# Plain attention: parts of q and k stored once, stacks put together by the loads in two sets of seven per batch, bias added by GpSimd in the attention

## The edit

The DRAM tensor of the stacks holds 6 parts a batch instead of 12, each once: high, middle, low of q, then low, middle, high of k. The projection lays its parts out in that order, so that one DMA stores them all: a batch's stores go from six DMAs to two in the plain and cosine projections (with v), from three to one for the queries and from four to two for the keys. The attention puts the stacks together when it loads: each stack half in three DMAs (three parts, two, one), for both units of a batch at once. With v that is two sets of seven DMAs a batch, where it was five DMAs a unit. All fourteen count on one semaphore per batch, so TensorE waits for a whole batch. Three batches (42 DMAs) are loaded ahead of the first maxima, where it was five units (25 DMAs). This holds for all three attentions. The bias add of GpSimd moves from the plain and cosine projections into the two plain attentions, once a batch, and VectorE's residual add waits for it.

```diff
         rest = sb("rest", [P, 2, NQ, T])
-        parts = sb("parts", [P, RING, NQ, 3, T], bf16)
+        parts = sb("parts", [P, RING, 3 * NQ, T], bf16)
         if has_v:
             v_ready, v_taken = sem("v_ready"), sem("v_taken")
+        def part(u, i):
+            if keys:
+                return parts[:, u, 2 - i:3 - i, :]
+            return parts[:, u, i:6 - i:5 - 2 * i, :] if NQ == 2 else parts[:, u, i:i + 1, :]
         turn = [ps(f"turn{u}", [P, 512]) for u in range(2)]
...
-        Q_COPIES = ((0, 3, 0, True), (3, 2, 1, True))
-        COPIES = (Q_COPIES + ((5, 1, 2, False),) if queries else
-                  ((6, 3, 0, False), (9, 2, 0, False), (11, 1, 0, False)) if keys else
-                  Q_COPIES + ((5, 4, 2, False), (9, 2, 3, False), (11, 1, 3, False)))
-        STORES = len(COPIES) + has_v
+        FIRST_PART = 3 if keys else 0
+        STORES = 1 + has_v
         ordered = sem("ordered")
...
                 sp.wait_ge(low, b + 1)
-                all_parts = parts[:, u, :, :, :].rearrange("p n k t -> p (n k) t")
-                for row, count, part, repeated in COPIES:
-                    dst = m.qk_dram[bass.ds(b, 1), row:row + count, :, :, :, :]\
-                        .rearrange("o r d x p t -> (o d x p) r t")
-                    some = (all_parts[:, part:part + 1, :].broadcast_to([P, count, T]) if repeated else
-                            all_parts[:, part:part + count, :])
-                    sp.dma_start(dst, some).then_inc(stored[u], 16)
+                dst = m.qk_dram[bass.ds(b, 1), FIRST_PART:FIRST_PART + 3 * NQ, :, :, :, :]\
+                    .rearrange("o r d x p t -> (o d x p) r t")
+                sp.dma_start(dst, parts[:, u, :, :]).then_inc(stored[u], 16)
...
-            def add_bias(j, u):
-                pool.wait_ge(normed, (j * RING + u) * TT + TT)
-                two = m.x[:, bass.ds(j * (RING * TT) + u * TT, TT), :]
-                bias = (m.out_bias if plain else m.proj_bias)[:, :]
-                nc.gpsimd.tensor_tensor(two, two, bias.unsqueeze(1).broadcast_to([P, TT, D]), ALU.add)
             def lowest(j, u):
                 pool.wait_ge(middle, b + 1)
-                nc.gpsimd.tensor_tensor(parts[:, u, :, 2, :], rest[:, u % 2, :, :], parts[:, u, :, 1, :],
+                nc.gpsimd.tensor_tensor(part(u, 2), rest[:, u % 2, :, :], part(u, 1),
                                         ALU.subtract).then_inc(low, 1)
                     run(rotated, j, u, 0)
-                else:
-                    run(add_bias, j, u, 0)
                 run(lowest, j, u, -LAG)
...
                     dve.wait_ge(low, b - 1)
-                nc.vector.tensor_tensor(rest[:, u % 2, :, :], qk[:, u, :, :], parts[:, u, :, 0, :],
+                nc.vector.tensor_tensor(rest[:, u % 2, :, :], qk[:, u, :, :], part(u, 0),
                                         ALU.subtract).then_inc(left, 1)
...
                     act.wait_ge(stored[u], j * (STORES * 16))
-                nc.scalar.activation(parts[:, u, :, 0, :], qk[:, u, :, :], ACT.Copy).then_inc(high, 1)
+                nc.scalar.activation(part(u, 0), qk[:, u, :, :], ACT.Copy).then_inc(high, 1)
                 act.wait_ge(left, j * RING + u + 1)
-                nc.scalar.activation(parts[:, u, :, 1, :], rest[:, u % 2, :, :], ACT.Copy).then_inc(middle, 1)
+                nc.scalar.activation(part(u, 1), rest[:, u % 2, :, :], ACT.Copy).then_inc(middle, 1)
...
     BATCHES = RING // 2
-    LEAD = 5
     QUAD = 4
...
         w_in = sem("w_in")
-        stack_in = [sem(f"stack_in{k}") for k in range(RING)]
+        stack_in = [sem(f"stack_in{g}") for g in range(BATCHES)]
         mrow_in = [sem(f"mrow_in{k}") for k in range(RING)]
...
         proj_ready, added = sem("proj_ready"), sem("added")
-        masked = sem("masked")
-        STACK_DMAS, MROW_DMAS = 5, 2
+        masked, biased = sem("masked"), sem("biased")
+        bias = None if causal else m.out_bias if m.serial == 1 else m.proj_bias
+        PIECES = ((qst, 0, 0, 3), (qst, 0, 3, 2), (qst, 0, 5, 1), (kst, 3, 0, 3), (kst, 4, 3, 2), (kst, 5, 5, 1))
+        STACK_DMAS, MROW_DMAS = 2 * len(PIECES) + 2, 2
         clears = m.serial == 1
...
-            def load(j, k):
-                b, p0 = j * BATCHES + k // 2, UP * (k % 2)
-                for x in range(2):
-                    for st, r0 in ((qst, 0), (kst, 6)):
-                        rows = m.qk_dram[bass.ds(b, 1), r0:r0 + 6, :, x, p0:p0 + UP, :]\
-                            .rearrange("o r d p t -> (o r d) p t")
-                        sp.dma_start(st[HALF * x:HALF * x + ROWS, k, :, :], rows).then_inc(stack_in[k], 16)
-                h0 = (H // 2) * (k % 2)
+            def load(j, k, x):
+                b, g = j * BATCHES + k // 2, k // 2
+                for st, part, row, count in PIECES:
+                    src = m.qk_dram[bass.ds(b, 1), part:part + count, :, x, :, :].rearrange("o r d p t -> (o r d) (p t)")
+                    r0 = HALF * x + row * HD
+                    sp.dma_start(st[r0:r0 + count * HD, k:k + 2, :, :].rearrange("c k p t -> c (k p t)"), src)\
+                        .then_inc(stack_in[g], 16)
+                h0 = (H // 2) * x
                 v = m.v_dram[bass.ds(b, 1), :, :, h0 * VW:(h0 + H // 2) * VW].rearrange("o p t c -> (o p) t c")
-                sp.dma_start(vst[:, k, :, :, :].rearrange("p t h c -> p t (h c)"), v).then_inc(stack_in[k], 16)
+                sp.dma_start(vst[:, k + x, :, :, :].rearrange("p t h c -> p t (h c)"), v).then_inc(stack_in[g], 16)
...
-            for k in range(LEAD):
-                load(0, k)
+            for k in range(0, 6, 2):
+                load(0, k, 0)
+                load(0, k, 1)
             bring_max(0, 0)
                     bring_max(j + (k + 1) // RING, (k + 1) % RING)
-                if has_unit(j, k, LEAD):
-                    if past(s - 2):
-                        sp.wait_ge(pv_done, s * 2 - 4)
-                    load(j + (k + LEAD) // RING, (k + LEAD) % RING)
+                if k % 2 and has_unit(j, k, 5):
+                    if past(s - 1):
+                        sp.wait_ge(pv_done, s * 2 - 2)
+                    load(j + (k + 5) // RING, (k + 5) % RING, 0)
+                if k % 2 == 0 and past(s) and has_unit(j, k, 4):
+                    load(j + (k + 4) // RING, (k + 4) % RING, 1)
                 if clears and k % 4 == 3:
...
                 if p == 0:
-                    pe.wait_ge(stack_in[k], (j + 1) * (STACK_DMAS * 16))
+                    pe.wait_ge(stack_in[k // 2], (j + 1) * (STACK_DMAS * 16))
                 place = max_ring[max_place(k, p)]
...
                 dve.wait_ge(proj_ready, b + 1)
+                if bias is not None:
+                    dve.wait_ge(biased, b + 1)
                 x = resid[:, bass.ds(b * TT, TT), :]
...
+            def add_bias(j, k):
+                x = resid[:, bass.ds((j * BATCHES + k // 2) * TT, TT), :]
+                nc.gpsimd.tensor_tensor(x, x, bias[:, :].unsqueeze(1).broadcast_to([P, TT, D]), ALU.add).then_inc(biased, 1)
             def step(j, k):
                     split(j + (k + 1) // RING, (k + 1) % RING)
+                if bias is not None and k % 2 == 0 and has_unit(j, k, 0):
+                    add_bias(j, k)
                 if causal and has_unit(j, k, 0):
...
-        m.qk_dram = dram("qk_stacks", (B, 12, HD, 2, PAIRS, T), bf16)
+        m.qk_dram = dram("qk_stacks", (B, 6, HD, 2, PAIRS, T), bf16)
         m.v_dram = dram("v_rows", (B, P, TT, H * VW))
```

## The program it belongs to

```python
# layer 0, "plain" attention
x_h = x.reshape(b, t, h, d).transpose(0, 2, 1, 3)
xw = einsum('bhtd,hde->bhte', x_h, w_att_val)
att = softmax(einsum('bhte,bhse->bhts', xw, x_h) / sqrt(d))
o = einsum('bhts,bhsd->bhtd', att, (x @ wv_w.T + wv_b) by heads)
out = o.reshape(b, t, e) @ out_w.T + out_b
# layer 1, "cosine" attention
q, k = rms_norm(q, q_scale), rms_norm(k, k_scale)
out = (softmax(q @ k.T * hd ** -0.5) @ v) @ Wproj + bproj
# whole
x = x + L0_attn(layernorm(x), ...)
x = x + L0_ffn(layernorm(x), ...)     # causal latent attention, then 4 experts
x = x + L1_attn(layernorm(x), ...)
x = x + L1_ffn(layernorm(x), ...)     # 8 experts
```

## The kernel as it stood

| | us |
|---|---|
| time, median of 3 runs (2401.45 to 2403.6) | 2403.57 |
| the profiled execution's own time | 2402.34 |
| its span in the trace | 2400.5 |

### Its profile

One profiled execution on the slowest core, in us unless ns is written; L12 is line 12 of the kernel. 1 busy time (PEld: TensorE's weight loads), 2 busy tenths in 40 slices (PEclk: granted clock), 3 DMA queues, 4 the chain that ended last, 5 costly groups with the idle time before them and its releaser, 6 DMA issues. The chain is left out here.

```text
span 2400.5 us, 58412 instructions
## 1 busy us (share of the span) xinstructions
PE 1779.3 (74%) x18220; PEld 1165.8 (49%) x18220; DVE 1604.3 (67%) x3058; ACT 1335.4 (56%) x2447; POOL 791.3 (33%) x1492
## 2 busy tenths in 40 slices
PE   4749999995579688888854299366599999851897
PEld 2424444443457455555534288233244444451786
DVE  7549999987946477777743033599699999753232
ACT  3538888883323376777621044277588888820343
POOL 5510000002423355555536354233100000046354
PEclk9559999998955599999965599678799999955999
DMA  6863333322434422222202466466422222132441
GB/s 187 265 179 112 104 112 101 112 83 78 132 103 138 127 79 79 76 78 79 65 27 86 143 218 217 110 193 200 142 83 80 79 81 80 43 122 77 134 122 53
DMA packets 350459, 274.98 MB, mean 115 GB/s; under 512 B 86707, under 2 KB 299599, under 8 KB 350336
## 3 DMA queue, kind: packets, MB, share of 16 engines
q1 hardware_dynamic: 339008, 248.40, 34.7%
q0 software_dynamic: 11328, 25.04, 3.0%
HBM read 142.03 MB, written 132.47 MB: 114 GB/s over the span
## 5 line engine op out<-in xcount | busy, mean ns | idle before, releaser
L976 DVE TENSOR_REDUCE plain_neg<-plain_max 128x4 f32<-128x1024 f32 x512 | 607.6, 1220 | 86.2 <-PE plain_max L766 83.8
L1085 ACT ACTIVATE plain_prob<-plain_exp 128x1024 f32<-128x1024 f32 x512 | 510.2, 1023 | 51.4 <-PE plain_exp L855 45.4
L976 DVE TENSOR_REDUCE causal_neg<-causal_max 128x6 f32<-128x768 f32 x256 | 238.9, 955 | 92.5 <-PE causal_max L773 91.2
L868 PE MATMUL plain_exp<-plain_prob,plain_vst 128*9 128x256 f32 x4096 | 271.4, 383 | 31.0 <-ACT plain_prob L1085 30.9
L1046 POOL TENSOR_TENSOR plain_msp<-plain_neg,plain_nil 128x16 bf16<-128x16 f32 x128 | 28.2, 220 | 706.3 <-DVE plain_neg L976 706.3
L766 PE MATMUL plain_max<-kept_kst,kept_qst 48*128 48x256 bf16 x2048 | 193.1, 278 | 87.9 <-DVE plain_neg L976 49.2
L1085 ACT ACTIVATE causal_prob<-causal_exp 128x768 f32<-128x768 f32 x256 | 197.0, 809 | 68.6 <-PE causal_exp L855 66.5
L855 PE MATMUL plain_exp<-kept_qst,kept_kst 50*128 50x256 bf16 x2048 | 200.5, 274 | 1.7 <-ACT plain_prob L1085 0.5
L1055 POOL TENSOR_SCALAR_AFFINE_SELECT causal_prob<-causal_prob 128x512 f32<-128x512 f32 x256 | 162.4, 634 | 0.0
L868 PEld LDWEIGHTS plain_exp<-plain_prob,plain_vst 128*9 128x9 f32 x4096 | 87.0, 90 | 145.6 <-ACT plain_prob L1085 64.7
L766 PEld LDWEIGHTS plain_max<-kept_kst,kept_qst 48*128 48x128 bf16 x2048 | 77.6, 95 | 146.1 <-DVE plain_neg L976 75.6
(11 more groups left out here) (306 smaller groups left out, 3895.8 us busy)
## 6 DMA issues: line engine op xcount, KB each, us to landing
kept_qst<-qk_stacks SPq DMA_DIRECT2D x384, 96.0 KB, 2.4
kept_kst<-qk_stacks SPq DMA_DIRECT2D x384, 96.0 KB, 2.3
e_wx<-w_experts SPq DMA_DIRECT2D x35, 514.5 KB, 4.1
slots<-plain_empty SPq DMA_DIRECT2D x16, 645.0 KB, 3.3
e_tok<-slots SPq DMA_DIRECT2D x40, 258.0 KB, 2.8
plain_vst<-v_rows SPq DMA_DIRECT2D x128, 72.0 KB, 2.4
e_tok<-places SPq DMA_DIRECT2D x35, 258.0 KB, 2.9
qk_stacks<-plain_parts SPq DMA_DIRECT2D x64, 128.0 KB
```

What stands on the lines that cost most here:

```text
L868: i = nc.tensor.matmul(place[32 * g:32 * g + VW, q0:T], vst[:, k, kt, h, :], prob[:, h // 2, h % 2, T * kt:T * kt + T - q0], start=kt == 0 ...
L976: nc.vector.tensor_reduce(neg[:, k % 2, :, :, p].rearrange("p t x -> p x t"), scores, AX.X, ALU.max, negate=True).then_inc(s_read, 1)
L1085: nc.scalar.activation(prob[:, p, :, 0:SW], exp_ring[EXP_AT[p]][:, :, 0:SW], ACT.Exp, scale=SCALE)\
```

## A guess before measuring

The prediction took SyncE's issue to bound the plain projection and VectorE the cosine projection. Its terms, 18 + 16 + 4 - 22 - 4 = 12 us gained, gave 2392 us, between 2372 and 2411 us.

## Measured

New time over old: 0.9897, so faster.

The kernel after the change takes 2375.75 us (median of 3 runs, 2375.42 to 2383.11) against 2403.57 us: 27.8 us less. The ratio is 0.9897, with a 95% interval of 0.9867 to 0.9927.

What follows compares the result with a forecast made beforehand.

Steps and rivals of the forecast that it cites:

- SyncE's issue limits the plain projection: Plain projection, once stores back up: SyncE spends 0.46 us on v and 2.68 us on five stack stores per batch.
- The stage would gain 18 us: Plain projection with two stores per batch: 25 batches save about 13 us, the tail some 5 us more.
- 2.75 us a batch: Plain projection's pace after the change, taken from TensorE at half clock being busy 2.55 us per batch.
- The bias holds up VectorE in the cosine projection: Cosine projection: GpSimd's bias delays VectorE's second normalization; without it 0.5 us less per batch, 16 us over 32.
- The starts of the attentions lose 22 us: Start of each attention: 42 loads ahead instead of 25, first maxima 6 to 9 us later, three attentions lose about 22.
- The shorter store tails of the later projections give 4 us: Ends of the three later projections: shorter store tails gain some 4 us.
- the steady attention units lose 4 us: Steady attention units of 5.9 us: two more SyncE issues take 1 us, the bias may hold VectorE; 4 us lost.

## Review

### Why the prediction was right in its direction and too small in its gain

The prediction was 2392 us, within 2372 to 2411, from a sum of 12 us gained; measured were 2375.75 us and 27.8. **Main cause: SyncE could not issue the plain projection's stores as fast as the other engines made them. With six DMAs a batch it came to a new batch every 3.53 us in the middle of the stage, where the batch needs 2.57; two DMAs take 0.7 us. That stage got 30.6 us shorter.** With the stores of this stage alone cut into five again, and no byte more, the kernel took 2398.87 us, and the stage gave back 23.3 of its 30.6 us. With the bytes of before in two stores it took 2379.99 us, and the batches nearly kept their pace.

- *SyncE's issue limits the plain projection.* This step was right. After the change SyncE waits 44.8 us in that stage for the parts it is to store; before, and with five stores put back, it waited 3.0 us. The Trainium skill, "DMA: Bandwidth & Descriptors", section "Issuing engines are not separate DMA queues", says that starting a DMA usually takes little time beside the transfer itself. Here the starts of six DMAs in one queue, 2.96 us a batch, held the stage and their transfers did not: the queue that moved 163 GB/s with six DMAs a batch moved 353 GB/s with three larger ones.
- *The stage would gain 18 us: 13 from the pace of 25 batches, 5 from the tail.* This is the step that failed, in its size. Measured over the stage's 31 intervals, the mean pace went from 3.36 to 2.57 us, which is 24.5 us (104.1 less 79.5), and the tail gave 6.1. Two readings made the 13 too small. The first is the pace after: the prediction took TensorE's half clock, 0.50 from 60 to 120 us, for a property of the stage and charged 2.75 us a batch. But the half clock came with the wait for the stores. Without that wait the granted clock was 1.00 until 78 us and 0.78 to 0.85 from there, and the batches kept, at either, the 2.57 us that they had before the backlog, which the same prediction had read from the trace. With five stores put back the clock was 0.50 from 54 us again, and even so SyncE found the parts ready. Over 25 batches the charge of 2.75 instead of 2.57 us is 4.5 us. The second is the pace before: 13 us in 25 batches, 0.52 each, means 3.27 us a batch, but once the stores had backed up the batches came every 3.55 us on average. This is the other 7 us.
- *The bias holds up VectorE in the cosine projection, 16 us.* This was right in kind, and 12.1 us in size: 0.5 us a batch was expected, and the pair of normalizations went from 1.76 to 1.38 us. A normalization that nothing holds still takes 0.33 us, and the first of each pair is still held by GpSimd's subtraction of the middle part. With the bias alone put back into the projections the kernel took 2388.59 us, and this stage got 10.7 us longer. The Trainium skill, "SBUF — State Buffer", section "Who interferes with whom", describes an exclusive lock on a port pair that VectorE and GpSimd share, and which an instruction keeps until it ends. The trace agrees: with the bias the pair ended 0.09 us after GpSimd's add, and without it 0.34 us after GpSimd's subtraction (1598.38 + 1.38 against 1598.26 + 1.16).
- *The starts of the attentions lose 22 us, since the first row maxima leave SyncE's queue 6 to 9 us later, behind 42 loads instead of 25.* This was right in kind; measured were 17.0 us, or 6.8, 4.9 and 5.3. The maxima left 5.2, 4.3 and 5.3 us later, because a load of the 42 took 0.44 to 0.45 us to issue, at or below the low end of the 0.45 to 0.52 assumed, and one of the 25 had taken 0.53 to 0.58. With the first maxima sent ahead of the third batch's loads the starts were 7.4 us shorter. What is left of the loss then, 9.6 us, fits TensorE's first products, which wait for fourteen loads instead of five and start 4.0 to 4.7 us later there; this was not tested by itself.
- *The shorter store tails of the later projections give 4 us, and the steady attention units lose 4 us.* The queries and keys projections gained 1.7 us, and the cosine tail is at most 1.4 of that stage's 12.1. The attentions lost 1.3 us from their first exp on.

The result lies within the range, but only 3.8 us above its lower end, and that it does is in part luck: the plain projection, the starts and the steady units came out better than counted, by 12.6, 5.0 and 2.7 us, and the cosine projection and the store tails together worse, by 6.2; without these 6.2 us it would have lain outside. The stages give -30.6 - 12.1 - 1.7 + 17.0 + 1.3 = -26.1 us; the remaining 0.7 of 26.7 lies in stages that the change leaves alone and is not explained. Between the second attention and the cosine projection the six traces of this case, whose code there is the same, differ by up to 2.8 us.

How the 30.6 us divide between number and bytes is known only to that extent: the number alone is 23.3 us, the bytes alone 5.0, and the last 2.3 need both or lie in the bias, whose return alone made this stage 0.7 us longer.

### What to carry to other kernels

Where a ring waits for DMAs, look at the issuing queue's own waits before the bandwidth. The queue here hardly ever waited for the parts that it stored (3.0 us in a stage of 118) and was the limit at a DMA share of 0.87 and at one of 0.53; merging its transfers gave most of the time, and their bytes alone cost 5.0 us. A low TensorE clock that is read in a stage which waits for something else may come with the wait, as the 0.50 did here: take the pace from a stretch of the same stage without the wait. And when work moves from stores to loads, count what now stands in the queue ahead of the first small transfer that everything waits for, and how many loads the first product waits for.

### What the runs showed of the hardware that was not expected

The granted clock of the plain projection fell with the waits for the stores, on the same TensorE instructions: it was 1.00 until 78 us with two stores a batch (7.94 us busy of a 12 us window) and 0.50 from 54 us with six (8.40 us busy of 12, for 27 recorded products in place of 38), just after VectorE's first wait for a store, which ended at 49.53 us. The wait is not all that moves it. With two stores the clock fell to 0.85 and 0.78 after 78 us although nothing waited for a store, and in the kernel that sends the first maxima earlier, whose plain projection is the same code, it was 0.82 from 54 to 102 us where the changed kernel had 0.91. The batches took 2.57 us in both.

In the plain projection the batches kept 2.57 us with the bias and without it, although the bias took GpSimd 1.1 us a batch there. The timeline reads as if the subtraction of the high part on VectorE set the pace, from 85.17 us to the next at 87.74 by way of ScalarE's two splits: its median is 1.27 us after the change and 0.68 before, and without the waits it overlaps GpSimd's subtraction of the batch ahead. No run tested this.
